# A fused attention and expert kernel: the gate exponential at the end of ScalarE's step, q and k weights loaded in halves, the last trip's table and slot scatters in other places

## The chip, the cores and the metric

The kernel runs on one core of one Trainium2 chip. The metric is the device time of one execution in microseconds (us), the median of several runs; lower is better. A core has five engines with their own instruction queues, which meet only at semaphores: TensorE (PE in the rows, PEld for its weight loads), VectorE (DVE), ScalarE (ACT), GpSimd (POOL) and SyncE (SP, which here only issues DMAs).

## The reference, cut to what matters

32 sequences of 256 tokens with 128 features pass one transformer layer.

```python
q, k, v = (einsum('qdh,bcd->bhcq', W, x) * s for W, s in ...)   # 16 heads of 64
p = softmax(where(causal, q @ k.T / 64, -inf)); z = einsum('dvh,bhcv->bcd', Wz, p @ v) * s2
x = layernorm(x + z)
top_w, top_idx = top_k(softmax(x.reshape(-1, 128) @ Wg), 2)     # 8 experts, weights scaled to sum 1
out = sum over the two experts e of top_w[e] * ((silu(x @ W1[e]) * (x @ W3[e])) @ W2[e])
x = layernorm(x + out)
```

## The kernel before, in words

**Attention stage.** Two batches make a trip of 16 steps, 16 trips in all. The first trip and the last are written out, trips 1 to 14 are a hardware loop (`trips`). A step k works on head pair k, on all engines at once, each pair at another stage of a software pipeline: TensorE computes scores of pair k, transposes the weights of pair k-3, projects q and k of pair k+1 and multiplies values of pair k-4; VectorE adds the mask and finds maxima of pair k (L922), copies the transposed weights of pair k-3 (L855) and inverts the sums of pair k-1 (L848); ScalarE takes the exponentials of pair k-1 in two halves (L731), between them a copy of Y (L703) and, in some steps, of a piece of V (L695), and ends with the copy of the projected pair k+1 out of PSUM (`qk_copy`, L682), for which TensorE's next scores wait; GpSimd scales pair k-1 by the inverses (L552). Steps 4 and 12 of a trip hold the mix with the output weights (L1219), by far TensorE's longest piece. What an engine does is the order written in its `step`, first to last.

**Projection weights.** q, k and v weights are 128x1024 each. They are loaded whole (L400), split by ScalarE into a high part (`w_high`, L676) and by VectorE into a low part (`w_low`, L836). The input is split likewise, by ScalarE (L688) and GpSimd (`split`, L561). GpSimd issues eight stores that blank the slot list (L515) and some index patterns (L518 to L524) before the first `split`.

**Routing.** In trips 1 to 15 the steps 9, 10, 11 and 12 also route the 512 tokens of the trip before: VectorE picks the first expert (`choose_first`, step 9) and the second (`choose_second`, step 10, which ends with `gap`, L976), ScalarE takes the exponential of the gap (`egap`, L761, step 11), VectorE makes gates and slots (step 12), and GpSimd writes eight groups of entries to the slot list with indirect DMAs (`scatter`, L541): four in step 12, one each in 13 and 14, two in 15. The last trip's own tokens are routed later, in steps 16 to 31 (`tail_at`), between pieces of the expert stage.

**Start of the expert stage.** In steps 1 to 4 of the last trip VectorE also computes the first 21 rows of a table of which expert a block of 512 gathered rows belongs to, in four parts (`early_table`); each is the first thing of its step. From step 8 on SyncE reads the table to load slots, and GpSimd gathers block 0 in steps 8 to 11 (one tile each) and block 1 after step 20 (`gather_unit(1)`). Then GpSimd normalises the last batch (`veps` L627 to `x1_cur` L603, steps 21 and 22), advances the entries, and gathers blocks and writes results (L580) in turn to the end of the 25 blocks of 512 rows; 35 blocks of 128 rows follow, then the sum of both experts' rows and the last norm.

```python
if at.has_route(CHOOSE + 2):            # ScalarE, step 11, between the two halves of exps
    act.wait_ge(gap_ready, at.trip() + 1)
    nc.scalar.activation(egap[:], gap[:], ACT.Exp).then_inc(egap_ready, 1)
...
SCATTERS = [(0, 4), (4, 5), (5, 6), (6, 8)]   # groups written in steps 12, 13, 14, 15
```

Of the kernel before, what the change touches and what calls it, by code (L numbers as in the profile page):

```python
# [14 lines left out]
P = 128  # L15
# [16 lines left out]
def layer_phase(nc, ctx, keep, xT, x, wq, wk, wv, wz, wg, w1, w3, w2, x1_half, slot_list, y, out):  # L32
# [134 lines left out]
    wq_landed = sem("wq_landed")  # L167
    wk_landed = sem("wk_landed")
# [149 lines left out]

    def raw_piece(n):
        n %= RAW  # L320
        return w_raw[:, n // 2, (n % 2) * F:(n % 2 + 1) * F]
# [72 lines left out]
    def _(sp):  # L394
# [4 lines left out]
        for dst, w, landed in ((wq_raw, wq, wq_landed), (wk_raw, wk, wk_landed), (wv_raw, wv, wv_landed)):  # L399
            sp.dma_start(dst, w).then_inc(landed, 16)  # L400
# [90 lines left out]
    def _(pool):  # L491
        nc.gpsimd.memset(ident[:], 0.0).then_inc(consts, 1)
# [14 lines left out]

        rows = slot_list.shape[0] // P
# [7 lines left out]

        for w, choice in ((0, 0), (1, N)):
            nc.gpsimd.iota(entry[:, :, w].bitcast(I32), pattern=[[P, GROUPS // 2], [choice, 2]], base=-P * GROUPS // 2,  # L518
                           channel_multiplier=1).then_inc(route_init, 1)
        nc.gpsimd.iota(entry_step[:], pattern=[[0, GROUPS * 2]], base=P * GROUPS // 2, channel_multiplier=0).then_inc(route_init, 1)  # L520
        nc.gpsimd.iota(desc_i[:], pattern=[[0, GROUPS // 2], [-1, E]], base=E, channel_multiplier=0).then_inc(route_init, 1)
        nc.gpsimd.iota(region_i[:], pattern=[[REGION, E]], base=0, channel_multiplier=0).then_inc(route_init, 1)
        for units, _size in LIST:
            nc.gpsimd.iota(tile_i[:, units], pattern=[[1, units.stop - units.start]], base=0, channel_multiplier=0).then_inc(route_init, 1)  # L524
# [30 lines left out]

        def split(b, j, n_trip):
            pool.wait_ge(xt_landed[j], n_trip)
            wait(pool, qk_done, (b - 1) * NP)
            wait(pool, v_done, (b - 1) * VC)
            pool.wait_ge(xt_hi_done, b + 1)  # L560
            nc.gpsimd.tensor_tensor(xT_lo[j][:], xT_raw[j][:], xT_hi[j][:].bitcast(F32), ALU.subtract).then_inc(xt_split, 1)  # L561
# [31 lines left out]
        def step(at):  # L593
# [41 lines left out]
        split(0, 0, 16)  # L635
# [37 lines left out]
    def _(act):  # L673
        def w_high(landed, raw, hi, scale):
            act.wait_ge(landed, 16)
            nc.scalar.activation(hi, raw, ACT.Copy, scale=scale).then_inc(w_hi_done, 1)  # L676
# [78 lines left out]
        def step(at):  # L755
            if at.has(-1):
                exps(at, 0)
            if at.has_route(CHOOSE + 2):
                act.wait_ge(gap_ready, at.trip() + 1)
                wait(act, entry_ready, at.trip())  # L760
                nc.scalar.activation(egap[:], gap[:], ACT.Exp).then_inc(egap_ready, 1)  # L761
# [5 lines left out]
            if at.has(1):  # L767
                qk_copy(at, 1)
            if at.hp == NP - 1 and at.has_batch(2):
# [63 lines left out]
    def _(dve):  # L833
        def w_low(raw, hi, lo, scale, n):
            dve.wait_ge(w_hi_done, n + 1)
            nc.vector.scalar_tensor_tensor(out=lo, in0=raw, scalar=scale, in1=hi.bitcast(F32),  # L836
# [622 lines left out]
```

## Time and profile before

| | |
|---|---|
| median of 3 runs | 1542.04 us (1543.64, 1537.50, 1542.04) |
| the profiled execution | 1539.58 us, span of the program 1537.8 us |
| busy: TensorE, weight loads | 1437.3 us (93%), 1168.8 us (76%) |
| busy: VectorE, ScalarE, GpSimd | 924.1 us (60%), 908.0 us (59%), 1014.1 us (66%) |
| chain that ended last, by engine | POOL 12%, PE 9%, issue 4%, DMA 2%, ACT 1%, DVE 1% |
| DMA | 80.10 MB, mean 52 GB/s |

A busy share is an average over stages. The attention stage takes some 1120 us and the expert stage some 370. In the rows a line reads: start (or engine and line), duration, operation, tiles written and read, shapes, and in brackets how long the engine had been idle before it and what ended that. "issue" means that it waited for nothing that the profile shows.

### The profile page before, as it was taken

What the parts mean: (1) busy time and instruction counts of PE and PEld (TensorE: products, weight loads), DVE (VectorE), ACT (ScalarE), POOL (GpSimd) and SP (SyncE); (2) the same over time, 40 slices, a digit from 0 to 9 for tenths busy, and PEclk for the clock granted to TensorE, in tenths of its full rate; (3) what the DMA queues carried; (4) which work ended last, traced back from release to release, by engine and by line L of the source; (5) the groups of instructions that cost most, each with busy time, mean ns of one, the idle gap of its engine ahead of it and who ended that gap; (6) DMA issues with size and microseconds to landing.
All of it is one profiled execution on the core that took longest, in us unless ns stands there. A gap on an engine that the chain in (4) does not pass through costs nothing. (4 is left out here: it accounts for less than half of the span.)

```text
span 1537.8 us, 40637 instructions
## 1 busy us (share of the span) xinstructions
PE 1437.3 (93%) x11029; PEld 1168.8 (76%) x11029; DVE 924.1 (60%) x4139; ACT 908.0 (59%) x3152; POOL 1014.1 (66%) x1694
## 2 busy tenths in 40 slices
PE   6999999999999999999999999999999999999950
PEld 4877777877777777777777787777778888888840
DVE  4657666576666666675766666677746444444445
ACT  6876666666666666666666666666632222224437
POOL 6866575666667575666667575666767777777742
PEclk9999999999999999999999999999999999999985
DMA  7100000000000000000000000000234545431236
GB/s 237 29 19 12 11 11 10 11 11 16 17 11 11 11 11 11 11 11 21 11 11 11 10 11 11 11 11 16 56 106 155 158 138 159 163 107 53 53 133 218
DMA packets 68711, 80.10 MB, mean 52 GB/s; under 512 B 29696, under 2 KB 55424, under 8 KB 65376
## 3 DMA queue, kind: packets, MB, share of 16 engines
q1 hardware_dynamic: 54304, 55.80, 11.5%
q0 software_dynamic: 13120, 18.72, 4.6%
q10 hardware_dynamic: 1152, 4.19, 0.7%
q14 instruction: 101, 0.83, 0.2%
q8 instruction: 34, 0.56, 0.2%
HBM read 34.22 MB, written 18.23 MB: 34 GB/s over the span
## 5 line engine op out<-in xcount | busy, mean ns | idle before, releaser
L552 POOL TENSOR_TENSOR p_all<-p_all,rinv 128x256 f32<-128x256 f32 (+1 forms) x1024 | 485.4, 505 | 318.9 <-DVE rinv L848 317.9
L922 DVE CUSTOM_DVE_ANT_0 psS<-psS,mask 128x256 f32<-128x256 f32 (+1 forms) x1024 | 335.7, 390 | 264.6 <-issue 182.1
L731 ACT ACTIVATE p_all<-psS,nmax 128x256 f32<-128x256 f32 (+1 forms) x1024 | 422.6, 426 | 3.1 <-DVE nmax L922 3.0
L682 ACT ACTIVATE qk_sb<-psT 128x512 f32<-128x512 f32 x256 | 152.9, 597 | 219.2 <-PE psT L1166 218.3
L855 DVE COPY pT_all<-psPT 128x384 f32<-128x384 f32 x512 | 276.1, 544 | 6.2 <-PE psPT L1189 6.2
L1178 PE MATMUL psS<-qk_sb 64*128 64x256 f32 (+1 forms) x2048 | 237.9, 350 | 5.6 <-ACT qk_sb L682 1.6
L1178 PEld LDWEIGHTS psS<-qk_sb 64*128 64x128 f32 x2048 | 181.1, 187 | 78.6 <-ACT p_all L731 34.4
L1189 PE MATMUL psPT<-ident,p_all 128*128 128x128 f32 x1536 | 226.1, 283 | 5.6 <-POOL p_all L552 4.2
L1210 PE MATMUL psYZ<-pT_all,v_sb 128*64 128x256 f32 (+1 forms) x2048 | 224.3, 340 | 0.5 <-ACT yT_sb L703 0.5
L731 ACT ACTIVATION_READ_ACCUMULATOR p_all<-psS,nmax 128x1 f32 x1024 | 218.3, 213 | 0.0
L1189 PEld LDWEIGHTS psPT<-ident,p_all 128*128 128x128 f32 x1536 | 164.1, 141 | 38.6 <-issue 5.7
L1164 PE MATMUL psT<-xT_hi,w_qkv 128*128 128x256 f32 x512 | 166.2, 325 | 21.5 <-POOL xT_lo L561 11.5
L1210 PEld LDWEIGHTS psYZ<-pT_all,v_sb 128*64 128x64 f32 x2048 | 124.7, 136 | 73.0 <-issue 1.6
L748 ACT ACTIVATE w_raw<-psS 128x512 f32<-128x512 f32 x135 | 80.5, 596 | 167.9 <-PE psS L1294 167.1
L580 POOL DMA_INDIRECT y<-pT_all,slots x135 | 132.0, 977 | 50.8 <-issue 37.2
L703 ACT ACTIVATE yT_sb<-psYZ 128x256 f32<-128x256 f32 x256 | 99.5, 388 | 109.7 <-PE psYZ L1219 99.3
L541 POOL DMA_INDIRECT slot_list<-entry,slot_u x128 | 127.1, 993 | 51.5 <-issue 27.5
L566 POOL DMA_INDIRECT xg<-x_half,slots x135 | 130.0, 963 | 40.3 <-issue 39.1
L1166 PE MATMUL psT<-xT_hi,w_qkv 128*128 128x256 f32 x512 | 145.1, 283 | 0.0
L1165 PE MATMUL psT<-xT_lo,w_qkv 128*128 128x256 f32 x512 | 144.9, 283 | 0.0
L922 DVE DVE_READ_ACCUMULATOR2_ANT nmax<- 128x1 f32 x1024 | 144.6, 141 | 0.0
L892 DVE TENSOR_TENSOR w_raw<-psS,w_raw 128x512 f32<-128x512 f32 x100 | 69.2, 692 | 117.4 <-ACT w_raw L748 115.0
(181 smaller groups left out, 2396.6 us busy)
## 6 DMA issues: line engine op xcount, KB each, us to landing
w_qkv<-f_up SPq DMA_DIRECT2D x25, 1024.0 KB
xT_raw<-in_xT SPq DMA_DIRECT2D x32, 128.0 KB, 2.2
x_res<-in_x SPq DMA_DIRECT2D x32, 128.0 KB, 2.5
w_raw<-in_w SPq DMA_DIRECT2D x16, 256.0 KB, 5.9
x_half<-x_cur SPq DMA_DIRECT2D x32, 128.0 KB, 1.9
p_all<-y SPq DMA_DIRECT2D x8, 512.0 KB, 5.9
v_sb<-y SPq DMA_DIRECT2D x8, 512.0 KB, 6.2
out<-yT_sb ACTq DMA_DIRECT2D x8, 512.0 KB, 4.6
```

The costliest lines, as they stand in the source:

```text
L552: last = nc.gpsimd.tensor_tensor(p[:, h, o:o + w], p[:, h, o:o + w], rinv[j][:, h, c:c + 1].to_broadcast([P, w]), ALU.mult)
L580: nc.gpsimd.indirect_dma_start(out=y, out_offset=bass.IndirectOffsetOnAxis(ap=slots[:, t, 1:2], axis=0), in_=rows_sb[:, t % YR], in_offset ...
L682: nc.scalar.activation(qk_sb[at.par(off)][:], T[:], ACT.Copy).then_inc(qk_ready, 1)
L731: nc.scalar.activation(p_sb[at.par(-1, PB)][:, h * PH + o:h * PH + o + w], S[j][:, h * BANK + o:h * BANK + o + w], ACT.Exp, bias=nmax[j][: ...
L855: nc.vector.tensor_copy(pT_sb[at.par(off)][:, h * PH:h * PH + PH], PT[:, h * BANK:h * BANK + PH]).then_inc(pT_evac, 1)
L922: nc.vector.tensor_tensor_reduce(out=s_ap, in0=s_ap, in1=mask[:, 2 * P - w:], scale=1.0, scalar=3.0e38, op0=ALU.add, op1=ALU.min, accum_ou ...
L1164: nc.tensor.matmul(out, hi[:, cols], xT_hi[j][:], start=True, stop=False)
L1165: nc.tensor.matmul(out, hi[:, cols], xT_lo[j][:], start=False, stop=False)
L1166: last = nc.tensor.matmul(out, lo[:, cols], xT_hi[j][:], start=False, stop=True)
L1178: last = nc.tensor.matmul(S[j][:, h * BANK + o:h * BANK + o + w], qk_sb[j][rows, q0:q0 + P], qk_sb[j][rows, C:C + w], start=True, stop=True)
L1189: last = nc.tensor.transpose(PT[:, h * BANK + oT:h * BANK + oT + P], p[:, h * PH + o:h * PH + o + P], ident[:])
L1210: last = nc.tensor.matmul(Y[h * HD:h * HD + HD, t * P:C], v_sb[jb][:, t, cols], keys, start=(t == 0), stop=(t == TC - 1))
```

## The change

Four places. (1) q and k weights come in two halves of 512 columns; the first halves of both are loaded and split first, and the copy of the first projected pair stands between the halves in ScalarE's program; TensorE waits for the rest of the weights at step 2 of the first trip; it runs four matmuls on constants before the first projection; GpSimd does the first `split` and the index patterns before it blanks the list. (2) The gate exponential goes from between the two halves of exponentials to behind `qk_copy`. (3) The four parts of the early table go from the start of steps 1 to 4 of the last trip to their end. (4) Of the last trip's eight scatters the last four go from steps 13 to 15 to step 17.

```diff
         load_xT(0, 0)
-        for dst, w, landed in ((wq_raw, wq, wq_landed), (wk_raw, wk, wk_landed), (wv_raw, wv, wv_landed)):
-            sp.dma_start(dst, w).then_inc(landed, 16)
+        for n, cols in enumerate(HALVES):
+            for dst, w, landed in ((wq_raw, wq, wq_landed), (wk_raw, wk, wk_landed)):
+                sp.dma_start(dst[:, cols], w[:, cols]).then_inc(landed[n], 16)
+        sp.dma_start(wv_raw, wv).then_inc(wv_landed, 16)
...
+        split(0, 0, 16)
+        for w, choice in ((0, 0), (1, N)):
+            nc.gpsimd.iota(entry[:, :, w].bitcast(I32), pattern=[[P, GROUPS // 2], [choice, 2]], base=-P * GROUPS // 2,
...
         rows = slot_list.shape[0] // P
...
-        for w, choice in ((0, 0), (1, N)):
-            nc.gpsimd.iota(entry[:, :, w].bitcast(I32), pattern=[[P, GROUPS // 2], [choice, 2]], base=-P * GROUPS // 2,
...
-            if at.k % (2 * NP) >= SCATTER and at.has_route(at.k % (2 * NP)):
+            if at.k % (2 * NP) >= SCATTER and at.has_route(at.k % (2 * NP)) and not (at.last and SCATTER < at.k < DRAIN):
                 for g in range(*SCATTERS[at.k % (2 * NP) - SCATTER]):
                     scatter(at.trip(), g)
+            if at.last and at.k == DRAIN + 1:
+                for g in range(SCATTERS[1][0], GROUPS):
+                    scatter(LAST - 1, g)
...
-        split(0, 0, 16)
         split(1, 1, 16)
...
                 exps(at, 0)
-            if at.has_route(CHOOSE + 2):
-                act.wait_ge(gap_ready, at.trip() + 1)
-                wait(act, entry_ready, at.trip())
-                nc.scalar.activation(egap[:], gap[:], ACT.Exp).then_inc(egap_ready, 1)
...
                 qk_copy(at, 1)
+            if at.has_route(CHOOSE + 2):
+                act.wait_ge(gap_ready, at.trip() + 1)
+                wait(act, entry_ready, at.trip())
+                nc.scalar.activation(egap[:], gap[:], ACT.Exp).then_inc(egap_ready, 1)
...
-        w_high(wq_landed, wq_raw, wq_hi, -SCALE)
-        w_high(wk_landed, wk_raw, wk_hi, 1.0)
-        w_high(wv_landed, wv_raw, wv_hi, 1.0 / H)
+        w_high(wq_landed[0], wq_raw, wq_hi, HALVES[0], -SCALE)
+        w_high(wk_landed[0], wk_raw, wk_hi, HALVES[0], 1.0)
         qk_copy(At(0, 0, True, False), 0)
+        w_high(wq_landed[1], wq_raw, wq_hi, HALVES[1], -SCALE)
+        w_high(wk_landed[1], wk_raw, wk_hi, HALVES[1], 1.0)
+        w_high(wv_landed, wv_raw, wv_hi, ALL, 1.0 / H)
...
-        w_low(wq_raw, wq_hi, wq_lo, -SCALE, 0)
-        w_low(wk_raw, wk_hi, wk_lo, 1.0, 1)
-        w_low(wv_raw, wv_hi, wv_lo, 1.0 / H, 2)
+        for n, cols in enumerate(HALVES):
+            w_low(wq_raw, wq_hi, wq_lo, cols, -SCALE, 2 * n)
+            w_low(wk_raw, wk_hi, wk_lo, cols, 1.0, 2 * n + 1)
+        w_low(wv_raw, wv_hi, wv_lo, ALL, 1.0 / H, 4)
...
         def step(at):
-            if at.last and 1 <= at.k < 5:
-                early_table(at.k - 1)
...
                 assign(at.trip())
+            if at.last and 1 <= at.k < 5:
+                early_table(at.k - 1)
...
         def step(at):
+            if at.first and at.k == 2:
+                pe.wait_ge(w_ready, 5)
+                pe.wait_ge(wg_ready, 1)
+                pe.wait_ge(wz_landed, 16)
...
         pe.wait_ge(consts, 10)
+        for _ in range(WARM):
+            nc.tensor.matmul(S[0][:, 0:2 * P], ident[:], mask[:], start=True, stop=True)
         pe.wait_ge(w_ready, 2)
         project(At(0, 0, True, False), 0)
-        pe.wait_ge(w_ready, 3)
-        pe.wait_ge(wg_ready, 1)
-        pe.wait_ge(wz_landed, 16)
         trips(pe, step, 4)
```

`WARM` is 4, `HALVES` are columns 0 to 511 and 512 to 1023, `ALL` all 1024.

## Rows read from the trace of the kernel before

**Rows 1.** Waits of the whole span: us in total, times, longest.

```profile
ACT egap L761 <- DVE gap L976: 23.4, 15, 1.6
PEld psT L1164 <- ACT v_sb L695: 13.7, 16, 0.9
POOL xg L566 <- issue: 39.1, 130, 0.3
```

**Rows 2.** Timeline of ScalarE in steps 9 to 11 of trip 5.

```profile
391.88 0.60 ACT L682 ACTIVATE qk_sb<-psT 128x512 f32<-128x512 f32 x1 [1.16 <-PE psT L1166]
...
395.94 0.60 ACT L682 ACTIVATE qk_sb<-psT 128x512 f32<-128x512 f32 x1 [0.88 <-PE psT L1166]
...
398.91 0.20 ACT L761 ACTIVATE egap<-gap 128x4 f32<-128x4 f32 x1 [1.57 <-DVE gap L976]
...
400.93 0.60 ACT L682 ACTIVATE qk_sb<-psT 128x512 f32<-128x512 f32 x1 [0.25 <-PE psT L1166]
...
404.35 0.60 ACT L682 ACTIVATE qk_sb<-psT 128x512 f32<-128x512 f32 x1 [0.81 <-PE psT L1166]
```

**Rows 3.** Timeline of VectorE, the maxima that begin steps 11 and 12, same trip.

```profile
398.80 0.42 DVE L922 CUSTOM_DVE_ANT_0 psS<-psS,mask 128x256 f32<-128x256 f32 x1
...
402.94 0.43 DVE L922 CUSTOM_DVE_ANT_0 psS<-psS,mask 128x256 f32<-128x256 f32 x1 [1.77 <-issue]
```

**Rows 4.** Timeline of all engines, first 22 us.

```profile
5.01 1.06 ACT L676 ACTIVATE w_qkv<-v_sb 128x1024 fp32r<-128x1024 f32 x1 [1.58 <-DMA v_sb<-in_wq]
5.25 4.51 POOL L515 DMA_DIRECT2D slot_list<-f  x8 [0.32 <-POOL f L511]
...
6.59 1.06 ACT L676 ACTIVATE w_qkv<-v_sb 128x1024 fp32r<-128x1024 f32 x1 [0.52 <-DMA v_sb<-in_wk]
...
9.08 1.23 DVE L836 SCALAR_TENSOR_TENSOR w_qkv<-v_sb,w_qkv 128x1024 fp32r<-128x1024 f32 x1 [0.18 <-ACT w_qkv L676]
...
11.49 0.55 PE L1164 MATMUL psT<-xT_hi,w_qkv 128*128 128x256 f32 x1 [11.49 <-POOL xT_lo L561]
...
15.84 0.43 DVE L922 CUSTOM_DVE_ANT_0 psS<-psS,mask 128x256 f32<-128x256 f32 x1 [4.04 <-PE psS L1178]
...
21.27 0.60 ACT L682 ACTIVATE qk_sb<-psT 128x512 f32<-128x512 f32 x1 [1.28 <-PE psT L1166]
```

**Rows 5.** Timeline of ScalarE: the copies that begin and end four steps, trip 5.

```profile
354.40 0.60 ACT L682 ACTIVATE qk_sb<-psT 128x512 f32<-128x512 f32 x1 [0.60 <-PE psT L1166]
...
369.60 0.60 ACT L682 ACTIVATE qk_sb<-psT 128x512 f32<-128x512 f32 x1 [0.83 <-PE psT L1166]
```

**Rows 6.** The same four steps in the last trip.

```profile
1041.85 0.60 ACT L682 ACTIVATE qk_sb<-psT 128x512 f32<-128x512 f32 x1 [1.43 <-PE psT L1166]
...
1059.25 0.60 ACT L682 ACTIVATE qk_sb<-psT 128x512 f32<-128x512 f32 x1 [0.80 <-PE psT L1166]
```

**Rows 7.** Timeline of VectorE in the last trip, first instruction of the table's second part.

```profile
1046.56 3.58 DVE L1008 COPY upto<-quads 128x8 f32<-128x8 f32 x1
```

**Rows 8.** Timeline of GpSimd in the last trip, steps 1 and 2.

```profile
1046.71 3.76 POOL L552 TENSOR_TENSOR p_all<-p_all,rinv 128x256 f32<-128x256 f32 x8
1053.11 1.90 POOL L552 TENSOR_TENSOR p_all<-p_all,rinv 128x256 f32<-128x256 f32 x4 [2.65 <-DVE rinv L848]
```

**Rows 9.** Timeline of GpSimd from step 15 of the last trip.

```profile
1113.53 1.01 POOL L541 DMA_INDIRECT slot_list<-entry,slot_u  x1 [0.16 <-issue]
...
1115.84 1.89 POOL L552 TENSOR_TENSOR p_all<-p_all,rinv 128x256 f32<-128x256 f32 x4
1117.90 1.00 POOL L566 DMA_INDIRECT xg<-x_half,slots  x1 [0.16 <-issue]
...
1128.66 0.20 POOL L627 TENSOR_TENSOR veps<-mv,eps 128x2 f32<-128x2 f32 x1 [6.00 <-DVE mv L875]
```

**Rows 10.** Timeline of TensorE, the last pair's transposes.

```profile
1116.96 0.74 PE L1189 MATMUL psPT<-ident,p_all 128*128 128x128 f32 x3 [2.13 <-POOL p_all L552]
```

**Rows 11.** Windows: stretch, busy us (instructions) by engine, granted clock, DMA share, GB/s.

```profile
1117.00:1121.00 4.00, 3.34 (x16) 1.86 (x18) 1.12 (x2) 0.38 (x1) 3.23 (x5) 0.51 0.21 26
```

More of the change, by code:

```diff
@@ L165, in layer_phase @@
     BLOCKS = [(C, 0), (0, P), (P, 2 * P)]
-    wq_landed = sem("wq_landed")
-    wk_landed = sem("wk_landed")
+    wq_landed = [sem(f"wq_landed{i}") for i in range(2)]
+    wk_landed = [sem(f"wk_landed{i}") for i in range(2)]
     wv_landed = sem("wv_landed")
@@ L317, in layer_phase @@
     assert len(pieces) == 2 * NP
+    WARM = 4
+    HALVES = [slice(0, H * HD // 2), slice(H * HD // 2, H * HD)]
+    ALL = slice(0, H * HD)
     def raw_piece(n):
@@ L491, in _, with split @@
     def _(pool):
+        def split(b, j, n_trip):
+            pool.wait_ge(xt_landed[j], n_trip)
+            wait(pool, qk_done, (b - 1) * NP)
+            wait(pool, v_done, (b - 1) * VC)
+            pool.wait_ge(xt_hi_done, b + 1)
+            nc.gpsimd.tensor_tensor(xT_lo[j][:], xT_raw[j][:], xT_hi[j][:].bitcast(F32), ALU.subtract).then_inc(xt_split, 1)
         nc.gpsimd.memset(ident[:], 0.0).then_inc(consts, 1)
@@ L506, in _ @@
                                 pattern=[[1, P]], channel_multiplier=-1).then_inc(consts, 1)
+        split(0, 0, 16)
+        for w, choice in ((0, 0), (1, N)):
+            nc.gpsimd.iota(entry[:, :, w].bitcast(I32), pattern=[[P, GROUPS // 2], [choice, 2]], base=-P * GROUPS // 2,
+                           channel_multiplier=1).then_inc(route_init, 1)
+        nc.gpsimd.iota(entry_step[:], pattern=[[0, GROUPS * 2]], base=P * GROUPS // 2, channel_multiplier=0).then_inc(route_init, 1)
+        nc.gpsimd.iota(desc_i[:], pattern=[[0, GROUPS // 2], [-1, E]], base=E, channel_multiplier=0).then_inc(route_init, 1)
+        nc.gpsimd.iota(region_i[:], pattern=[[REGION, E]], base=0, channel_multiplier=0).then_inc(route_init, 1)
+        for units, _size in LIST:
+            nc.gpsimd.iota(tile_i[:, units], pattern=[[1, units.stop - units.start]], base=0, channel_multiplier=0).then_inc(route_init, 1)
         rows = slot_list.shape[0] // P
@@ L515, in _ @@
             pool.dma_start(slot_list.rearrange("(p r) w -> p r w", r=rows)[:, part], blank[:, part]).then_inc(lists_written[g], 16)
-        for w, choice in ((0, 0), (1, N)):
-            nc.gpsimd.iota(entry[:, :, w].bitcast(I32), pattern=[[P, GROUPS // 2], [choice, 2]], base=-P * GROUPS // 2,
[L519 to L524, printed above, removed]
         def split_piece(n):
@@ L554, in scale @@
                 last.then_inc(p_scaled, 1)
[L556 to L561, printed above, removed]
         x1_rows = x1_half.rearrange("b c d -> (b c) d")
@@ L833, in _, with w_low @@
     def _(dve):
[L834 removed]
+        def w_low(raw, hi, lo, cols, scale, n):
             dve.wait_ge(w_hi_done, n + 1)
[L836 removed]
+            nc.vector.scalar_tensor_tensor(out=lo[:, cols], in0=raw[:, cols], scalar=scale, in1=hi[:, cols].bitcast(F32),
                                            op0=ALU.mult, op1=ALU.subtract).then_inc(w_ready, 1)
[L839 to L841 removed]
+        for n, cols in enumerate(HALVES):
+            w_low(wq_raw, wq_hi, wq_lo, cols, -SCALE, 2 * n)
+            w_low(wk_raw, wk_hi, wk_lo, cols, 1.0, 2 * n + 1)
+        w_low(wv_raw, wv_hi, wv_lo, ALL, 1.0 / H, 4)
         def invert(at, off, h):
```

4 lines of the change are left out of this document (2 added, 2 removed).

## The prediction

> **What bounds the kernel now.** I read the page for shares, then the waits, then the timeline step by step, since a share of 93% for TensorE says nothing about which wait a step ends on. Three things stand out.
>
> In the waits, ScalarE's gate exponential waits 15 times for `gap`, 23.4 us in all, 1.6 us at most [rows 1]: the same wait once in every trip that routes. The view does not say whether it costs anything; the timeline does. `qk_copy` paces the attention stage, because the next scores wait for it. The step with `choose_first` runs from 391.88 to 395.94, 4.06 us; the next one, which also has a V piece but holds the exponential, runs to 400.93, 4.99 us [rows 2]. In it ScalarE idles 1.57 us before the exponential, with the copies of Y and V and half of the exponentials behind it, and TensorE's projection waits for that V copy: up to 0.9 us, 16 times [rows 1]. So 0.93 us of the 1.57 reaches the pace, 15 times.
>
> At the start TensorE's first matmul stands at 11.49, released by GpSimd's `split` [rows 4]. GpSimd had been issuing the blank stores since 5.25 for 4.51 us [rows 4], while both weights were there by 6.59. At the other end of the attention stage GpSimd is late: TensorE idles 2.13 us for the last scaling [rows 10], which two scatters preceded [rows 9]. From the last normalisation on GpSimd's descriptors set the pace of the gathers: 130 of the 135 waited for nothing but issue [rows 1]. So what moves that normalisation moves the end.
>
> **The change, part by part.** I make the sum against the profiled execution, 1539.58 us (span 1537.8 us, 1.8 us around it). It lies 2.5 us under the median; the three runs reach from 1537.5 to 1543.64, so I take their middle, 1540.5, as the base of the forecast.
>
> *(2) Gate exponential.* Removed: the idle 1.57 us from the middle of the step. Added: one exponential of 0.20 us behind `qk_copy`, before the next pair's exponentials. Its input is ready at 398.91 [rows 2]; the new `qk_copy` would begin at 395.94 + 4.06 = 400.00, so it waits for nothing. The 0.20 us it puts before the next exponentials is covered by ScalarE's 0.81 us of idle before the next `qk_copy` [rows 2]; without that cover it would be 3 us over 15 trips. VectorE needs the result in step 12, behind its maxima at 402.94 [rows 3], 2 us after it. Is VectorE late next? Its maxima of step 11 start at 398.80 directly behind `choose_second`, those of step 12 after 1.77 us of idle [rows 3]: with the step 0.93 us shorter 0.84 us of idle is left. Bounds: 0.93 x 15 = 14.0 us at best; if GpSimd or VectorE take half of it back, 7. The nearest row is the step before, which has the same work without the wait, so I take 14 trips of 0.93 and 0.6 for the last one: 13.6 us.
>
> *(1) Prologue.* q was awaited until 5.01 and k, as long, until 6.59: 1.58 us for each 512 KB, 0.79 for a half [rows 4]. The first halves then land near 4.2 and 5.0. ScalarE takes about 0.6 us for a half (half of 1.06), VectorE 0.65 (half of 1.23) [rows 4]: both low parts are ready at 5.0 + 0.6 + 0.7 = 6.3. `split` needs only the input and stands before the stores. So the first projection starts near 6.3 instead of 11.49: 5.2 us. What is late next is VectorE: the other low parts stand before its first maxima in its program. ScalarE makes their high parts after the first `qk_copy` (8.6 by then), 0.6 + 0.6 + 1.06 to 10.9; the low part of v takes until 12.1, casts of constants about 1 us more (estimated from the 15.84 - 4.04 = 11.80 at which VectorE became idle, against the end of v's low part at 10.31 [rows 4]). So the first maxima come near 13.1 instead of 15.84, only 2.7 us earlier. But TensorE and ScalarE are 5 us ahead by then and VectorE's second maxima follow at once; the copy at 21.27 [rows 4] depends on the second projection behind the second scores, not on VectorE, and comes 5 us earlier. Ends: 2.7 us, if VectorE's lag stays, and 6.2 if the four added matmuls also let the array speed up a step sooner; they run from 2.7 us on, while TensorE had nothing to do, and end before 6.3 even at 0.8 us each. I take 5.1, nearest to the row that waits for `split` alone. Side effects: two more DMAs on SyncE's queue delay its later loads by about 1 us; GpSimd's stores begin some 2 us later, so SyncE, which waits for them before it loads the down weights and further pieces, starts those later. They are used eight steps on: nothing. The wait at step 2 of the first trip is for parts ready at 12.1, before TensorE gets there (about 16).
>
> *(3) Early table.* Four steps take 15.20 us in trip 5 [rows 5] and 17.40 in the last trip [rows 6]: the parts cost 2.2 us. Most is one copy of 128x8 that takes 3.58 us [rows 7]; it ends at 1050.14, and GpSimd's run of eight scalings goes on from 1046.71 to 1050.47 [rows 8]. The end of a step and the start of the next are the same place in VectorE's program, so the change moves each part by one step: the first part now meets the run of eight, the second one four scalings of 1.90 us [rows 8], and the fourth falls beside TensorE's mix, where it is free. The trace agrees with a rule of the Trainium skill, SBUF — State Buffer, section Who interferes with whom: GpSimd and a VectorE instruction with two SBUF inputs or in a two-port mode lock each other out for a whole instruction. By it the first part is blocked too, for up to the 3.76 us of the run, and this place would gain nothing: 23.9 us in the sum below. Ends: 2.2 us gained (the new places hide all), 1.2 us lost (first part held 3.4 us as that copy was, with none of it hidden). I take 1.2 gained: a hold of some 2 us, part of it under VectorE's idle. The table is complete one step later, some 3 us; SyncE reads it four steps on.
>
> *(4) Scatters.* Two of them end 2.5 us after the scaling before them (1113.53 - 0.16 to 1115.84) [rows 9]; four are 4.8 us that leave the way of the last scaling. Its sums are ready in time as far as ScalarE's exponentials go, so it ends 4.8 us earlier. TensorE's 2.13 us gap [rows 10] goes, and with it the stretch behind it at a granted clock of 0.51 [rows 11], mostly at the lower level (1.2 of 2.4 GHz), worth some 1.7 us (half of the 3.34 us that TensorE is busy in it). Added: four scatters and then block 1's gathers on GpSimd in step 17 and after. GpSimd idled 6.00 us before `veps` [rows 9]; 4.8 of it is filled. It is then ready at 1122.67 (1128.66 - 6.00), as before, and `veps` comes when the mix of the last batch is done, 4.8 to 6.6 us earlier, that is at 1122.1 to 1123.9. GpSimd sets the lower end: 1128.66 - 1122.9 = 5.7 us. Block 1 is gathered about as late as before while TensorE is ready 5 us earlier, so TensorE waits there, but block 2 comes from the queue behind `veps` and decides. Ends 4 and 5.8; I take 5.2.
>
> Sum: 13.6 + 5.1 + 1.2 + 5.2 = 25.1 us; 1540.5 - 25.1 = 1515.4 us (1514.5 against the profiled execution).
>
> **The rivals.** *VectorE takes the step over.* Its maxima of step 11 follow `choose_second` without a gap [rows 3]; should that, not ScalarE, end the step, half of (2) stays away: 1522. Against it: 1.77 us of idle one step on [rows 3].
>
> *VectorE's lag stays in the prologue*, its queue of low parts now the bound: (1) gives 2.7, 1518.
>
> *The first part of the table is held for 3.4 us*: (3) turns to a loss of about 1 us, 1517.6. For it: the place is the one where the copy was held [rows 7, 8].
>
> *The scatters only change places.* GpSimd's work is the same, so if the last mix does not come earlier (4) gives nothing: 1520.6. Against it: the 6.00 us of idle [rows 9].
>
> *Slower.* The exponential now stands before the next pair's exponentials. If `gap` came late there, all of them wait. The cover is 400.00 + 0.60 - 398.91 = 1.7 us until the new place plus the 0.81 us of idle [rows 2]; what goes beyond 2.5 us is lost in each of 15 trips. To eat the 25.1 us and lose 0.5% more (7.7) it takes 2.2 us beyond, a `gap` 4.7 us late; at 5 us late the time is 1540.5 - 25.1 + 37.5 = 1553. A hold like that of 3.58 us [rows 7] in `choose_second` would go most of the way, but 15 equal waits of 1.6 us [rows 1] show none.
>
> **How the numbers follow.** Forecast 0.66; lag 0.10; table held 0.10; scatters 0.07; VectorE's step 0.05; slower 0.02. A measurement of this kernel tells about 0.5% (7.7 us) from no change. All but the last lie beyond that; I leave 0.04 for two or three rivals together with unforeseen waits. Faster 0.94, same 0.04, slower 0.02. The range goes from the lowest run less the best ends (1537.5 - 28) to one rival with the highest base (1543.64 - 19): 1509 to 1525.
>
> **What would show it.** Right: the wait of `egap` gone, steps of 4.06 us in place of 4.99; the first matmul of a projection near 6.3 and the third `qk_copy` near 16.2; `veps` 5 us closer to the last maxima and no stretch of half clock behind them. Wrong: steps of 4.5 us or more with VectorE's maxima late, `veps` waiting for GpSimd's own queue, a table instruction of 3 us.

## The result and the profile after

| | before | after |
|---|---|---|
| median (lowest to highest, 4 runs each) | 1541.98 us (1537.50 to 1543.64) | 1516.47 us (1515.93 to 1517.54) |
| the profiled execution; span | 1539.58; 1537.8 us | 1515.93; 1514.2 us |
| ratio of the times, 95% interval | | 0.9841 [0.9825, 0.9857] |

Forecast were 1515.4 us and a range of 1509 to 1525: the total came out as predicted. Its terms did not all. The starts of the `qk_copy` instructions, numbered by the head pair that they copy, cut both profiled executions into the same stretches:

| stretch | before | after | gain | forecast |
|---|---|---|---|---|
| start to copy of pair 16, place (1) | 76.02 | 72.84 | 3.2 | 5.1 |
| pair 16 to 240, trips 1 to 14, place (2) | 961.34 | 948.25 | 13.1 | |
| pair 245 to 255, rest of the last trip, place (2) | 46.23 | 45.43 | 0.8 | 13.6 with the row above |
| pair 241 to 245, the four steps of place (3) | 17.41 | 16.80 | 0.6 | 1.2 |
| pair 255 to the last `veps`, place (4) | 23.18 | 17.67 | 5.5 | 5.2 |
| last `veps` to the end | 409.17 | 408.72 | 0.5 | 0 |

With the one step that is left out (4.49 us in both) these are, to rounding, the whole difference of 23.6 us between the spans. A row is one execution against one: trips 1 to 14 take 948.25 to 951.88 us in the twelve profiles in which the wait costs nothing, and nearly all of that difference lies in step 1 of single trips. Step 11, where the wait stood, is steady: 4.06 us in each of the fourteen trips of the kernel after, 5.00 in each of before.

**Gate exponential.** ScalarE's timeline, steps 9 to 12 of trip 5, kernel after (start, duration, operation; in brackets the idle time before and what ended it):

```profile
388.99 0.60 ACT L691 ACTIVATE qk_sb<-psT 128x512 f32<-128x512 f32 x1 [0.89 <-PE psT L1178]
...
393.05 0.60 ACT L691 ACTIVATE qk_sb<-psT 128x512 f32<-128x512 f32 x1 [0.97 <-PE psT L1178]
393.54 0.20 ACT L777 ACTIVATE egap<-gap 128x4 f32<-128x4 f32 x1
393.64 0.47 ACT L740 ACTIVATE p_all<-psS,nmax 128x256 f32<-128x256 f32 x1
...
396.46 0.60 ACT L691 ACTIVATE qk_sb<-psT 128x512 f32<-128x512 f32 x1 [0.72 <-PE psT L1178]
```

Step 11 takes 393.05 - 388.99 = 4.06 us where it took 4.99 [rows 2]. The exponential has no bracket: it waits for nothing, and the view of waits has no line for `egap` any more [rows 1]. The next step ends after 3.41 us, with 0.72 us of idle before its copy where there had been 0.81 [rows 2]: the 0.20 us put before the exponentials are paid out of idle time. VectorE keeps its slack too; its maxima of step 12 come after 0.83 us without work (1.77 before [rows 3]):

```profile
395.06 0.43 DVE L932 CUSTOM_DVE_ANT_0 psS<-psS,mask 128x256 f32<-128x256 f32 x1 [0.83 <-issue]
```

**Prologue.** TensorE's timeline, kernel after: the added matmuls, the first projection, and the scores of the first four pairs, eight matmuls each. The four added matmuls show as eight instructions.

```profile
2.75 3.78 PE L1382 MATMUL psS<-mask,ident 128*128 128x256 f32 x8 [2.75 <-POOL tri L518]
...
6.69 0.58 PE L1176 MATMUL psT<-xT_hi,w_qkv 128*128 128x256 f32 x1 [0.16 <-DVE w_qkv L847]
...
8.81 0.92 PE L1190 MATMUL psS<-qk_sb 64*128 64x256 f32 x8 [0.78 <-ACT qk_sb L691]
...
13.59 0.97 PE L1190 MATMUL psS<-qk_sb 64*128 64x256 f32 x8 [2.95 <-ACT qk_sb L691]
...
18.46 1.65 PE L1190 MATMUL psS<-qk_sb 64*128 64x256 f32 x8
...
23.10 0.92 PE L1190 MATMUL psS<-qk_sb 64*128 64x256 f32 x8
```

ScalarE's timeline of the same stretch:

```profile
12.45 0.21 ACT L794 ACTIVATE wg_sb<-wg_sb 128x8 f32<-128x8 f32 x1 [1.32 <-DMA wg_sb<-in_wg]
...
12.87 0.58 ACT L691 ACTIVATE qk_sb<-psT 128x512 f32<-128x512 f32 x1
...
16.17 0.60 ACT L691 ACTIVATE qk_sb<-psT 128x512 f32<-128x512 f32 x1 [0.60 <-PE psT L1178]
...
21.55 0.60 ACT L691 ACTIVATE qk_sb<-psT 128x512 f32<-128x512 f32 x1 [1.58 <-PE psT L1178]
```

And the windows (stretch, busy us with instructions of PE, PEld, DVE, ACT, POOL, granted clock, DMA share, GB/s):

```profile
10.60:13.60 3.00, 0.05 (x3) 0.04 (x2) 2.36 (x12) 1.68 (x5) 2.06 (x4) 1.00 0.99 370
13.60:21.00 7.40, 6.62 (x29) 5.05 (x30) 2.90 (x21) 5.29 (x20) 4.63 (x7) 0.55 0.98 299
21.00:27.00 6.00, 4.54 (x35) 3.58 (x33) 3.08 (x18) 4.63 (x15) 3.97 (x7) 0.99 1.11 303
```

The duration of eight score matmuls tells TensorE's pace: 0.92 us at the upper level of the clock (2.4 GHz), 1.65 at the lower (1.2 GHz). The first scores run at the upper level. Then TensorE idles 2.95 us, because the second `qk_copy` (12.87) stands on ScalarE behind the doubling of the gate weights, and that waits 1.32 us for their DMA (12.45). Behind that idle time the granted clock is 0.55 over the stretch from 13.6 to 21; the third scores take 1.65 us, and the step from the third to the fourth copy takes 5.38 us (16.17 to 21.55), where the kernel before, with third scores of 0.92 us, took 3.47. A lead of 5.1 us at the third copy (21.27 before [rows 4]) is down to 3.2 at the fourth and stays there.

**Table and scatters.** VectorE and GpSimd, kernel after, end of step 1 of the last trip:

```profile
1030.17 3.70 DVE L1057 TENSOR_TENSOR used<-count,region_f 128x8 f32<-128x8 f32 x1
```
```profile
1030.45 3.76 POOL L566 TENSOR_TENSOR p_all<-p_all,rinv 128x256 f32<-128x256 f32 x8
```

And the last scaling of that run by itself:

```profile
1033.81 0.39 POOL L566 TENSOR_TENSOR p_all<-p_all,rinv 128x128 f32<-128x128 f32 x1
```

An instruction on 128x8 elements takes 3.70 us. It ends at 1033.87, just after GpSimd has gone from the seventh scaling to the last of its run of eight, 0.34 us before the run ends; the 3.58 us copy of before also ended 0.33 us before its run did, at 1050.14 [rows 7, 8]. The copies that bound the four steps, ScalarE's timeline:

```profile
1025.57 0.60 ACT L691 ACTIVATE qk_sb<-psT 128x512 f32<-128x512 f32 x1 [1.43 <-PE psT L1178]
...
1042.37 0.60 ACT L691 ACTIVATE qk_sb<-psT 128x512 f32<-128x512 f32 x1 [0.81 <-PE psT L1178]
```

The steps gain 0.6 us on those of before [rows 6] in spite of it. GpSimd's timeline from the last scalings on:

```profile
1091.59 3.75 POOL L566 TENSOR_TENSOR p_all<-p_all,rinv 128x256 f32<-128x256 f32 x8 [0.28 <-DVE rinv L860]
1095.51 1.04 POOL L555 DMA_INDIRECT slot_list<-entry,slot_u  x1 [0.17 <-issue]
...
1104.49 0.95 POOL L573 DMA_INDIRECT xg<-x_half,slots  x1 [0.30 <-issue]
1105.47 0.20 POOL L637 TENSOR_TENSOR veps<-mv,eps 128x2 f32<-128x2 f32 x1
```

The scalings run on in one piece, four scatters and four gathers stand behind them, and `veps` comes 0.03 us after the last gather, where it came after 6.00 us of idle [rows 9]. VectorE has `mv` ready at about 1104.0, so GpSimd's own queue now holds `veps` for some 1.5 us. TensorE's 2.13 us gap [rows 10] and the low clock behind it [rows 11] are gone; the windows give a granted clock of 1.00 there:

```profile
1097.00:1101.00 4.00, 3.40 (x31) 3.05 (x32) 0.15 (x1) 2.74 (x5) 3.09 (x4) 1.00 0.09 12
```

### The profile page after: what moved, and what is told of

It is laid out like the page before. It is cut to its first block, busy times and chain, and to the rows that moved or that the text cites. A ratio compares the mean times of both kernels' runs of the same rounds, so it can differ in the third digit from the quotient of the medians.

```text
span 1514.2 us, 40660 instructions
## 1 busy us (share of the span) xinstructions
PE 1433.3 (95%) x11037; PEld 1168.7 (77%) x11037; DVE 924.6 (61%) x4141; ACT 907.3 (60%) x3154; POOL 1014.6 (67%) x1694
## 4 chain that ended last, share of the span: by engine, by line
PE 77%; POOL 12%; issue 5%; DMA 2%; DVE 2%; ACT 1%; SPq 1%; POOLq 0%; ACTq 0%; DVEq 0%
PE psS L1190 14%; PE psPT L1201 13%; PE psYZ L1222 13%; PE psYZ L1231 8%; POOL xg L573 6%; POOL y L587 5%; PE psT L1176 4%; PE psT L1177 4%; PE psT L1178 4%; PE psT L1239 3%; PE psT L1241 2%; PE psT L1240 2%; PE psS L1335 1%; PE psS L1337 1%; PE psYZ L1356 1%
```

## The experiments

**One place undone at a time.** The first four kernels shared their runs of the kernel before (1542.67 us, median of 7), so the kernel after, by its own ratio, would stand near 1518.1 there.

*u_exp*: the gate exponential back between the halves.

```diff
+            if at.has_route(CHOOSE + 2):
+                act.wait_ge(gap_ready, at.trip() + 1)
+                wait(act, entry_ready, at.trip())
+                nc.scalar.activation(egap[:], gap[:], ACT.Exp).then_inc(egap_ready, 1)
             if at.has(-5):
...
                 qk_copy(at, 1)
-            if at.has_route(CHOOSE + 2):
...
```

> The changed kernel with the gate exponential alone put back between the two halves of exponentials. Theory: the stall sits in one step of each routed trip and adds nothing elsewhere, so steps 11 take 4.99 us again instead of 4.06, in trips 1 to 14 by 0.93 and in the last by 0.8: about 13.8 us more than the changed kernel's 1516.5, that is 1530.3, a ratio to the kernel before of 0.992. Rival (VectorE ends the step together with ScalarE, or the gain was in part made by the other places): half of it, about 1523, with steps 11 near 4.5 us.

Measured: 1533.99 us (1531.11 to 1535.46), ratio 0.9942 [0.9922, 0.9963]; the median is some 16 us over the kernel after. The wait is back, as the view of waits shows (total, times, longest), and step 11 takes 4.99 us:

```profile
ACT egap L770 <- DVE gap L988: 23.2, 15, 1.6
```

So the first and largest term is the wait, and 0.93 us of 1.6 in each trip is what it cost.

*exp_after_v* tells which of the things behind the wait set the price: the exponential stays between the halves, but behind the copies of Y and V in place of before them.

```diff
             aux_copy(at)
+            if at.has_route(CHOOSE + 2):
...
             if at.has(-1):
                 exps(at, 1)
             if at.has(1):
                 qk_copy(at, 1)
-            if at.has_route(CHOOSE + 2):
...
```

> The changed kernel with the gate exponential behind the copies of Y and V and before the second half of exponentials. Theory: what the old place cost is the V copy behind it, for which TensorE's next projection waits; the wait for the gap then stands behind that copy, is over before the second exponentials matter, and steps 11 take 4.06 to 4.2 us, the span within 3 us of the changed kernel's. Rival (any wait of ScalarE inside the step is paid, the second exponentials as much as the V copy): steps 11 of 4.5 us or more, the span 7 us or more longer.

Measured: one run, 1518.68 us; step 11 takes 4.06 us, as in the kernel after. The V copy and the wait, ScalarE's timeline of trip 5:

```profile
391.89 0.60 ACT L704 ACTIVATE v_sb<-psT 128x512 f32<-128x512 f32 x1
393.18 0.20 ACT L773 ACTIVATE egap<-gap 128x4 f32<-128x4 f32 x1 [0.69 <-DVE gap L988]
...
394.26 0.60 ACT L691 ACTIVATE qk_sb<-psT 128x512 f32<-128x512 f32 x1
```

ScalarE still waits 0.69 us and the step is no longer for it. So the price came by the copies behind the wait, and the half of exponentials behind them had room. That of the two it was the V copy is read from the kernel before, where TensorE's projection waited for it [rows 1]; Y and V were not moved one by one.

*u_table*: the four parts back at the start of their steps.

```diff
         def step(at):
+            if at.last and 1 <= at.k < 5:
+                early_table(at.k - 1)
...
-            if at.last and 1 <= at.k < 5:
-                early_table(at.k - 1)
```

> The changed kernel with the four table parts alone put back at the start of steps 1 to 4 of the last trip. Theory: the copy that is the second part's first instruction is held by GpSimd's run of eight scalings again (3.6 us), and the four steps take 17.4 us instead of 16.8: 0.6 us more, 1517.1, no difference that the times can tell. Rival (the table's place is worth what the last trip lost before, 2.2 us): 1518.7.

Measured: 1520.88 us (1519.69 to 1522.56), ratio 0.9855 [0.9839, 0.9872]. That interval overlaps the one of the kernel after, so the total doesn't tell them apart; the stretch does: the four steps take 17.70 us against 16.80. The held copy is back, VectorE's timeline:

```profile
1035.83 3.62 DVE L1020 COPY upto<-quads 128x8 f32<-128x8 f32 x1
```

The end of step 1 and the start of step 2 are one place in VectorE's program, so the hold is neither saved nor added: in the kernel after it is the first part that is held there (3.70 us), in this one and the kernel before the second. The 0.9 us lie behind it. Of the copies that bound the steps, the third step takes 5.00 us here and 4.59 in the kernel after, the fourth 4.50 and 4.02. In VectorE's timeline the rest of the held part takes 1.19 us here (1039.48 to the maxima at 1040.67) and 0.78 there (1033.91 to 1034.69), and the fourth part, 1.20 us ahead of the maxima at 1048.66 here, is followed there by the work of the mix's step alone.

*mid_table* moves all parts one step further from the run of eight; the third and fourth share step 4.

```diff
-            if at.last and 1 <= at.k < 5:
-                early_table(at.k - 1)
+            if at.last and 2 <= at.k < 5:
+                early_table(at.k - 2)
+            if at.last and at.k == 4:
+                early_table(3)
```

> The changed kernel with the table's parts one step later still: the first two at the end of steps 2 and 3 of the last trip, the third and the fourth at the end of step 4. Theory: what costs is a VectorE instruction that meets GpSimd's run of eight scalings at the end of step 1; no table instruction takes more than 1 us, and the four steps take 15.3 to 15.9 us instead of 16.8. Rival (it is the length of the parts, wherever they stand): 16.5 us or more.

Measured: one run, 1519.26 us; the four steps take 15.49 us, 0.3 over the 15.20 of trip 5 [rows 5], so all but that of the table's price is gone. The first instruction was held all the same, for 1.90 us:

```profile
1038.67 1.90 DVE L1059 TENSOR_TENSOR used<-count,region_f 128x8 f32<-128x8 f32 x1
...
1043.53 0.34 DVE L1022 COPY upto<-quads 128x8 f32<-128x8 f32 x1
```
```profile
1034.91 5.63 POOL L566 TENSOR_TENSOR p_all<-p_all,rinv 128x256 f32<-128x256 f32 x12
1043.23 1.91 POOL L566 TENSOR_TENSOR p_all<-p_all,rinv 128x256 f32<-128x256 f32 x4 [2.68 <-DVE rinv L860]
```

GpSimd worked without a break until 1040.54, and the instruction ended at 1040.57, so the expectation that no table instruction takes more than 1 us was wrong. The copy at 1043.53 stands beside a run of four that had just begun and takes 0.34 us, where the same copy takes 0.16 later, in the expert stage; it ends 0.03 us after the first of the four scalings:

```profile
1043.23 0.61 POOL L566 TENSOR_TENSOR p_all<-p_all,rinv 128x256 f32<-128x256 f32 x1 [2.68 <-DVE rinv L860]
```

The gain of 1.3 us over the kernel after is in one stretch; best and best_nowarm below show it again (15.48 and 15.49 us), against 16.78 to 16.84 in the nine profiles with the parts as in the kernel after. The total is within what times differ by.

*u_scat*: the four scatters back in steps 13 to 15.

```diff
-            if at.k % (2 * NP) >= SCATTER and at.has_route(at.k % (2 * NP)) and not (at.last and SCATTER < at.k < DRAIN):
+            if at.k % (2 * NP) >= SCATTER and at.has_route(at.k % (2 * NP)):
...
-            if at.last and at.k == DRAIN + 1:
-                for g in range(SCATTERS[1][0], GROUPS):
-                    scatter(LAST - 1, g)
```

> The changed kernel with the last trip's scatters alone put back in steps 13 to 15. Theory: the last scaling ends 4.8 us later, TensorE waits for it by 2 us and runs at the lower clock behind it, and the last batch's veps comes 5.5 us later with GpSimd idle 6 us before it: 1522.0. Rival (the four scatters only change places and the last mix sets the end either way): within 1 us of 1516.5.

Measured: 1524.47 us (1522.97 to 1526.25), ratio 0.9879 [0.9861, 0.9897]; the stretch from pair 255 to `veps` takes 23.57 us against 17.67. TensorE's wait for the last scaling, GpSimd's idle time before `veps` and the low clock return together; TensorE's timeline, GpSimd's, and the windows:

```profile
1102.60 0.52 PE L1198 MATMUL psPT<-ident,p_all 128*128 128x128 f32 x3 [2.13 <-POOL p_all L566]
```
```profile
1114.67 0.19 POOL L634 TENSOR_TENSOR veps<-mv,eps 128x2 f32<-128x2 f32 x1 [6.38 <-DVE mv L884]
```
```profile
1104.00:1108.00 4.00, 3.52 (x19) 1.88 (x19) 0.56 (x1) 0.61 (x2) 3.09 (x4) 0.50 0.36 46
```

So the fourth term is 5.9 us here, and its mechanism is the one that was forecast.

*u_prol*: places (2) to (4) in the kernel before, with its old prologue.

```diff
-        for n, cols in enumerate(HALVES):
-            for dst, w, landed in ((wq_raw, wq, wq_landed), (wk_raw, wk, wk_landed)):
-                sp.dma_start(dst[:, cols], w[:, cols]).then_inc(landed[n], 16)
-        sp.dma_start(wv_raw, wv).then_inc(wv_landed, 16)
+        for dst, w, landed in ((wq_raw, wq, wq_landed), (wk_raw, wk, wk_landed), (wv_raw, wv, wv_landed)):
+            sp.dma_start(dst, w).then_inc(landed, 16)
...
```

> The kernel before with places 2 to 4 of the change, that is, the changed kernel with the old prologue. Theory: 3.2 us more than the changed kernel, 1519.7, and the copy of pair 8 at 43.3 us instead of 40.1. Rival (the prologue is worth the 5.1 us by which the third copy came earlier): 1521.6, with the copy of pair 8 at 45 us or more.

Measured: 1522.05 us (1519.92 to 1524.28), ratio 0.9861 [0.9844, 0.9878], a median some 4 us over the kernel after, with overlapping intervals. The first projection stands at 11.49 as before, the copy of pair 8 at 44.99 us. In the kernel before, with the same prologue, that copy stood at 43.31. There the scores of the third pair took 0.92 us, here 1.65: the moment at which TensorE speeds up is not the same from one execution to the next. So it was the rival's figures that came (1521.6, and 45 us): against this execution of the old prologue the new one keeps 44.99 - 40.14 = 4.85 us, against the kernel before 43.31 - 40.14 = 3.2. TensorE's timeline of u_prol, scores of the second to the fourth pair:

```profile
18.00 1.65 PE L1181 MATMUL psS<-qk_sb 64*128 64x256 f32 x8 [0.78 <-ACT qk_sb L685]
...
23.49 1.65 PE L1181 MATMUL psS<-qk_sb 64*128 64x256 f32 x8
27.95 0.92 PE L1181 MATMUL psS<-qk_sb 64*128 64x256 f32 x8
```

Added up, the four places are worth 15.6 + 2.2 + 5.9 + 3.1 = 26.8 us by the differences of the ratios from 0.9841, each uncertain by some 3.5 us (a median against a median, each interval about 2.5 us to either side), against 24.5 for all together. All four share the interval of the kernel after, so the sum is less certain still. That none lives on another is seen better in the stretches: u_table changes only that of the four steps, u_scat that from pair 255 to `veps`, and in u_exp, beside trips 1 to 14, only that from pair 245 to 255 (46.24 against 45.43), all others up to `veps` but the prologue's and trips 1 to 14 being within 0.1 us of the kernel after's.

**What became of the prologue's 5 us.** Three kernels ask whether the added matmuls, or the wait for the gate weights, took back the rest.

*warm0*: without the four matmuls on constants.

```diff
-    WARM = 4
+    WARM = 0
```

> The changed kernel without the four matmuls on constants. Theory: they only decide when the clock rises first, and the idle 3 us behind the first scores undo it: the first projection at 6.6 us takes 1.6 us instead of 1.35, and the copy of pair 8 comes within 1.5 us of 40.1 to 42.4, where it was in three executions of the new prologue. Rival (they carry the prologue's gain): pair 8 at 43 us or later.

Measured: one run, 1518.63 us; the copy of pair 8 at 38.47, earlier than in any execution with the matmuls but that of the next kernel, and a little earlier than the expectation had it. The first projection starts at 7.46, not 6.6, since the first half of k reached ScalarE at 6.00 here and at 5.28 in the kernel after. TensorE's timeline, scores of the first three pairs:

```profile
9.86 1.65 PE L1190 MATMUL psS<-qk_sb 64*128 64x256 f32 x8 [0.78 <-ACT qk_sb L691]
...
13.87 0.92 PE L1190 MATMUL psS<-qk_sb 64*128 64x256 f32 x8 [0.78 <-ACT qk_sb L691]
...
18.02 0.92 PE L1190 MATMUL psS<-qk_sb 64*128 64x256 f32 x8
```

The first scores are slow, which costs little, since the second ones wait for ScalarE in either kernel: 0.78 us here, 2.95 in the kernel after. From the second scores on the pace is the full one and stays so.

*late_wg_v*: with the matmuls; ScalarE doubles the gate weights in step 3 (TensorE waits for it in step 5), and VectorE makes the low part of v behind step 0's work.

```diff
+            if at.first and at.k == 3:
+                act.wait_ge(wg_landed, 16)
+                nc.scalar.activation(wg2_sb[:], wg_sb[:], ACT.Copy, scale=2.0).then_inc(wg_ready, 1)
...
-        act.wait_ge(wg_landed, 16)
-        nc.scalar.activation(wg2_sb[:], wg_sb[:], ACT.Copy, scale=2.0).then_inc(wg_ready, 1)
...
-        w_low(wv_raw, wv_hi, wv_lo, ALL, 1.0 / H, 4)
...
+            if at.first and at.k == 0:
+                w_low(wv_raw, wv_hi, wv_lo, ALL, 1.0 / H, 4)
...
+            if at.first and at.k == 5:
+                pe.wait_ge(wg_ready, 1)
...
-                pe.wait_ge(wg_ready, 1)
```

> The changed kernel with ScalarE's doubling of the gate weights moved from the prologue to step 3 of the first trip, and VectorE's low part of the v weights moved behind step 0. Theory: of the 5.1 us that the prologue gained at the third copy 1.9 are given back in step 2, because TensorE idles 3 us for the second copy, which stands behind the wait for the gate weights, and its clock falls; here the second copy comes near 11.6 instead of 12.9, TensorE idles about 1.7 us, the third copy comes near 14.6 and that of pair 8 at 36.5 to 38.5 instead of 40.1. Rival (the clock falls whatever stands there, or another wait takes over): pair 8 at 39.5 us or later.

Measured: one run, 1514.78 us. TensorE idles 2.03 us before the second scores, the clock stays up, the copy of pair 8 stands at 36.79. Another wait did take over in part: ahead of its second `qk_copy` ScalarE now waits 0.97 us for the DMA of the second batch's input.

Since these were single executions, four kernels were timed in five rounds each.

*after_again*: the kernel after, no edit.

> The changed kernel itself, for a comparison on the same chip with the two that follow: 0.984 of the kernel before, pair 8 copied at 40 to 42.4 us, with the first idle of TensorE of some 3 us and the fall of its clock behind it.

Measured: 1518.08 us (1516.45 to 1522.01), ratio 0.9848 [0.9822, 0.9873]; pair 8 at 39.79, idle 2.95 us before the second scores, the third scores at 1.65 us: the same picture as in the first profile.

*best*: late_wg_v and mid_table together (both diffs stand above).

> The changed kernel with the gate weights and v's low part out of the prologue (as in late_wg_v) and the table's parts at the end of steps 2 to 4 (as in mid_table). Theory: both add up, 3.5 us at pair 8 and 1.3 us in the four steps, 4.8 us less than the changed kernel: about 1512 where that takes 1517, ratio to the kernel before 0.981. Rival (the prologue's gain depends on where the clock's fall happens to lie and is not there in other executions): less than 2 us.

Measured: 1518.19 us (1514.33 to 1521.59), ratio 0.9843 [0.9818, 0.9867]. The four steps of the table take 15.48 us as in mid_table, but the prologue did not repeat: TensorE idled 2.72 us, the clock fell, pair 8 stood at 39.64. One better execution had been no evidence; the rival was right. The gate weights are out of the way here, and yet TensorE idles almost as long: ScalarE waits 1.49 us for the second batch's input in the same place. TensorE's timeline and ScalarE's:

```profile
13.06 0.92 PE L1194 MATMUL psS<-qk_sb 64*128 64x256 f32 x8 [2.72 <-ACT qk_sb L691]
...
17.89 1.65 PE L1194 MATMUL psS<-qk_sb 64*128 64x256 f32 x8
```
```profile
12.01 0.42 ACT L697 ACTIVATE xT_hi<-xT_raw 128x256 fp32r<-128x256 f32 x1 [1.49 <-DMA xT_raw<-in_xT]
```

*best_nowarm*: best with `WARM = 0`.

> The kernel best without the four matmuls on constants. Theory: with the long idle gone the added matmuls raise the clock some 5 us sooner, which the first projection, scores and second projection use; without them pair 8 comes 1 to 2 us later than in best. Rival (they matter no more than in warm0, where pair 8 came at 38.5 without them): within 0.5 us of best or earlier.

Measured: 1515.54 us (1514.20 to 1517.70), ratio 0.9826 [0.9804, 0.9848]; pair 8 at 37.33, third scores at 0.92 us. I had expected it later than best; it came earlier.

*warm0_again*: warm0 once more.

> The changed kernel without the four matmuls on constants, a second time, with times. Theory (formed from the runs so far): with them the clock rises near 7 us, TensorE then idles 3 us and in most executions the clock falls again for 7 us or more; without them it rises once, near 13 us, when the steps already follow each other, and stays. So pair 8 is copied at 37.5 to 39.0 us again, against 39.8 to 42.4 in seven executions with them, and the ratio to the kernel before is 0.983 against 0.984 to 0.985, a difference that the times can hardly tell. Rival (the 38.5 of the first run was chance): 40 us or later, the clock falling once after its rise.

Measured: 1516.60 us (1514.25 to 1522.05), ratio 0.9841 [0.9823, 0.9859]; pair 8 at 38.80, third scores at 0.92 us. The second scores, at 13.48, still take 1.65 us, so the rise did not come near 13 us as the theory had it, but later.

Over all profiled executions, the copy of pair 8 by prologue:

| prologue | copy of pair 8, us | third scores |
|---|---|---|
| old (before, u_prol) | 43.31, 44.99: mean 44.15 | 0.92, 1.65 |
| new, with matmuls (after, u_exp, u_table, u_scat, exp_after_v, mid_table, after_again) | 40.14, 41.32, 42.39, 40.69, 40.93, 40.92, 39.79: mean 40.88 | 1.65 in all seven |
| new, without (warm0, warm0_again) | 38.47, 38.80: mean 38.64 | 0.92 in both |
| reordered, with (late_wg_v, best) | 36.79, 39.64 | 0.92, 1.65 |
| reordered, without (best_nowarm) | 37.33 | 0.92 |

By these means the halves and the early `split` are worth 44.15 - 38.64 = 5.5 us, and with the matmuls 40.88 - 38.64 = 2.2 of them are gone. The first three groups don't overlap, but two of them have two members, and the old prologue, which has no such matmuls either, shows third scores of 0.92 us once and of 1.65 once. So that the matmuls take the 2.2 us back is likely and not shown: when the clock rises differs between executions of one kernel too. best_nowarm has the lowest median of all kernels, but its interval overlaps that of the kernel after: a gain of 2 to 3 us that the stretches show and the times don't settle.

## Why the prediction was right, and where it was not

**What bounds the kernel, and term (2)**, held: 13.6 forecast, 13.9 measured, 0.94 us in each of the fourteen trips and 0.8 in the last. The reading that decided it was to set a step against its neighbour with the same work, not to multiply the wait itself: 15 waits of 1.57 us would have promised 23.4. exp_after_v adds what the rows had only suggested, that the copies behind the wait carried the price. The rivals of this term (VectorE takes the step over; `gap` late at the new place) did not come: 0.83 us of idle before VectorE's maxima, no wait at the exponential.

**Term (4)** held in size (5.5 against 5.2) and in its steps: gap, low clock and the idle time before `veps` went, and GpSimd's queue set the lower end. The last wait there is as the text had it, `veps` directly behind a gather.

**Term (3)** was 0.6 where 1.2 stood (0.9 by u_table). The step that failed is "a hold of some 2 us, part of it under VectorE's idle": the hold is a full one of 3.70 us, as long as the one that went with the second part. The rival with that hold was right about it and wrong about the price, a loss of 1 us: it added the new hold and left out that the old one goes, since both are at the one place beside the run of eight. The gain is what u_table showed behind the hold. The Trainium skill, SBUF — State Buffer, section Who interferes with whom, was right about the first part being blocked, and this case bears it out for an instruction with two SBUF inputs. The block lasted longer than the section's one whole instruction, though: one scaling takes 3.76 / 8 = 0.47 us, and the holds last 3.58 to 3.75 us in every profiled execution in which the table's first or second part met the run of eight. So the trace of before agreed with the section in that the copy was held, not in how long. Here the measurement decides.

**Term (1)** was the one mis-sized: 3.2 us where 5.1 stood, and 4.85 against u_prol, whose old prologue ran its third step at the lower level as the kernel after did. So by that comparison most of the miss of 1.9 us, 4.85 - 3.2 = 1.7, lies in the execution of the kernel before, which happened to run its third step at the upper level. The early steps came as worked out: first projection at 6.69 (6.3), first maxima at 12.93 (13.1), third copy at 16.17 (16.2). What failed is that the lead at the third copy was carried on whole. The sentence on the added matmuls, that they "run from 2.7 us on, while TensorE had nothing to do", has a sped-up array as the upper end and nothing for a fall behind it. In the kernel after TensorE reached the upper level early, ran out of work behind ScalarE's waits, and did the third step at the lower level. (They also ended at 6.53, not before 6.3: 0.95 us each where 0.8 was put.) And "two more DMAs on SyncE's queue delay its later loads by about 1 us" was seen and priced at nothing: the gate weights' DMA is issued at 6.6 us where it was at 4.9, and ScalarE waits for it ahead of the second `qk_copy`; without that wait, in best, it waits for the second input there. The rival "VectorE's lag stays" has nearly the measured size, but not the mechanism: at the third copy the 5.1 us were there.

That the total came within 1.1 us owes something to the errors being small beside the first term, which is more than half of it, and something to luck: the sum of the terms was 25.1 us, the two profiled spans differ by 23.6 and the medians by 25.5.

**Open** stays when TensorE speeds up, and so what the matmuls cost. With them nine executions gave 1.65 us for the third scores eight times, by three paths. In after, after_again, exp_after_v and best the first scores take 0.92 us, and the fall comes behind 2.46 to 2.95 us of idle time; u_table has a fast first projection and slow scores from the first on; u_exp, u_scat and mid_table show no early rise at all. What goes with an early rise that still stands at the first scores is in the traces: in the four, and in late_wg_v, the first projection follows the added matmuls after at most 0.16 us, in the other four after 0.51 to 1.13 us, because the first half of k came later (ScalarE starts on it at 5.63 to 6.07 us, in the five at 5.09 to 5.28). TensorE's timeline of u_exp, beside the 0.16 of the kernel after:

```profile
7.47 0.58 PE L1176 MATMUL psT<-xT_hi,w_qkv 128*128 128x256 f32 x1 [0.94 <-DVE w_qkv L847]
```

Why the three without a rise have slow third scores too, where warm0 with an equally late first projection (7.46) has fast ones, is not shown, so the idle time behind the first scores can explain the loss in some executions and not in all. The wait for the gate weights alone was not tried without the other edit of late_wg_v.

## What to carry to other kernels

Price a wait in the middle of an engine's step by the difference between that step and a neighbour with the same work, and move it behind the instruction that others wait for. Warming TensorE ahead of its first work did not visibly pay here, and in four executions the higher clock was lost again behind a gap; measure the prologue with and without, in several executions. When a short VectorE instruction takes microseconds, look at GpSimd's row over it, and move the instruction away from GpSimd's backlog, not merely to another place beside it.

## What the runs showed of the hardware that I had not expected

**TensorE's pace at the start differs between executions of one kernel.** With the old prologue, scores take 0.92 us from 22.82 on in the kernel before and from 27.95 on in u_prol; two executions with the prologue of late_wg_v differ by 2.85 us at pair 8. Terms of 2 to 3 us in a prologue can't be told from single profiles.

**The view of windows gives a granted clock of 1.00 also where the pace is the lower one, early in the program.** u_prol from 14 to 21 us, with scores of 1.65 us inside:

```profile
14.00:21.00 7.00, 6.22 (x28) 5.20 (x28) 2.57 (x15) 2.87 (x11) 1.99 (x2) 1.00 1.08 299
```

There the duration of the matmuls is the better witness.

**A hold by GpSimd can span several of its instructions, and ends with one of them.** A VectorE instruction on 128x8 elements beside a run of eight scalings ended 0.02 to 0.04 us after the seventh of them in all eleven executions that show it; one beside the rest of a run of twelve ended 0.02 to 0.03 us after the last; a copy beside a run of four ended 0.03 us after the first. Which scaling it is was not explained.

**Trips of the hardware loop are not all alike.** In after_again step 1 is 0.2 to 0.8 us longer than usual in six trips, and the stretch of pairs 16 to 240 takes 951.07 us; in the first profile of the same kernel it takes 948.25. In the longest of these VectorE idles 3.49 us before its maxima, where the same step of the first profile has 2.00, and the profile shows nothing that it waited for:

```profile
144.79 0.43 DVE L932 CUSTOM_DVE_ANT_0 psS<-psS,mask 128x256 f32<-128x256 f32 x1 [3.49 <-issue]
```

The cause was not tried; it alone moves two executions of one kernel apart by 3 us.
